# Routing experts by small tables of picks: rows gathered by token number, results added into the residual in memory

## The chip, the cores and the metric

The kernel runs on one core of one Trainium2 chip. The metric is the device time of one execution in microseconds (us); lower is better. Engines are named as in the profile: PE is TensorE, DVE is VectorE, ACT is ScalarE, POOL is GpSimd, and SP is SyncE, which here only issues transfers (DMAs). POOL issues those whose rows are picked by a list of numbers (indirect DMAs).

## The reference

There are 8 sequences of 512 tokens with 256 numbers each (4096 tokens). Four sub-layers each add their result to the residual x: a windowed attention with a SwiGLU block, a mixture of experts, a full attention, and the same mixture of experts again. The change is in the mixture of experts:

```python
        cap = int(K * CAP_FACTOR * ((N + E - 1) // E))       # K = 2, E = 8, N = 4096: cap = 1024
        logits = xf @ gate_w.T
        scores = jax.nn.softmax(logits, axis=-1)
        topv, topi = jax.lax.top_k(scores, K)
        gates = topv / jnp.sum(topv, axis=-1, keepdims=True)
        ...
            loc_in = jnp.cumsum(mask, axis=0) - 1 + offset[None, :]
        ...
        valid = loc < cap
        flat_idx = jnp.where(valid, topi * cap + loc, 0)
        ...
        disp = disp.at[flat_idx.reshape(-1)].add((xf[:, None, :] * w[:, :, None]).reshape(-1, Dm))
        h = jax.nn.relu(jnp.einsum('ecd,ehd->ech', de, fc1_w) + fc1_b)
        eo = jnp.einsum('ech,ehd->ecd', h, fc2_w) + fc2_b
        gathered = eo.reshape(E * cap, Dm)[flat_idx]
        out = jnp.sum(gathered * (gates * w)[:, :, None], axis=1)
```

Each token goes to its best two experts. Its place in an expert is the number of earlier tokens that chose it, first choices of all tokens ahead of second choices; a token whose place is 1024 or more is dropped there.

## The kernel before

The residual stays in SBUF as `y_res`, 32 tiles of 128 tokens. The two mixtures carry the prefixes `m_` and `n_`; the attention between them is `b_`. Each mixture has three blocks in a row, with a barrier of all engines between them.

*Statistics* (`statistics`, L139 to L182): SP issues the loads of the gate, the counting table, the biases and the weights of the first two experts (`m_fc`), while DVE turns the row statistics into mean and 1/deviation.

*Routing* (`route`, L1188). A loop goes over the 8 sequences, two in a turn (buffer c). DVE normalises a sequence (L1256), PE turns it (L1353), ACT copies it out (L1247), PE makes the logits (L1369), and DVE finds the two largest (L1271 to L1281). POOL copies each normalised sequence into `z_all` (L1228). After the loop DVE counts, for all 32 tiles at once, how many earlier tokens chose each expert (L1290 to L1313, with PE's L1380 and L1381 for the sum over partitions), and from it the slots (L1320 to L1331). First the first choices are done and POOL scatters 32 tiles of rows to `slots_in` in memory (L1234, 128 rows of 1 KB each), then the second.

*Experts* (`experts`, L953). There are 16 steps of 512 slots, two for each expert. SP loads a step's rows from `slots_in` (L1010), PE turns them (L1148), DVE splits them in two parts (L1080, L1082), PE multiplies by the first weights (L1165, 48 matmuls), ACT adds the bias and cuts at zero (L1071), PE multiplies by the second (L1177, 32 matmuls), DVE adds the bias (L1111) and SP stores the rows to `slots_out` (L1026). PE turns step n+1 between the two products of step n. DVE splits the next expert's weights (L1089, L1093), which SP reloads when an expert is done (L1004, L1006). When all 16 steps are stored, POOL gathers each token's two results (L1056, 64 indirect DMAs through 8 buffers), and DVE adds each with its weight to `y_res` (L1130). In `m_` DVE also takes each finished tile's row statistics (L124); in `n_` SP stores the result in four pieces (L1042).

At start-up SP fills `slots_in` with zeros (L144, behind the loads). Semaphores set the order everywhere. A `Chain` makes a small DVE operation wait for the one before; in a loop the awaited number is worked out in registers.

## Time and profile before

| | us |
|---|---|
| median of 3 runs | 3156.94 |
| the three runs | 3159.3, 3155.91, 3156.94 |
| span of the profiled execution, first to last instruction | 3159.2 |
| a run's time that fits this span (0.1 over it) | 3159.3 |
| PE busy | 2312.0 (73%) |
| DVE busy | 1414.0 (45%) |
| ACT busy | 733.5 (23%) |
| POOL busy | 419.7 (13%) |

The table says how much each engine works over the whole span, not what it waits for. In a row of the timeline the first number is the start in us from the span's start, the second the time taken, and the square bracket names how long the engine sat idle before and who ended it. "SPq" rows are SP's issues, not the transfer itself. A DMA's time to landing runs from its issue to the arrival of its semaphore. The granted clock is TensorE's as a share of 2.4 GHz.

### The profile page before, as it was taken

The page shows a single profiled execution, that of the slowest core. Times are in us where ns is not written, and L with a number is a line of the kernel's source. Part 1 is how long each engine was busy: PE and PEld are TensorE (multiplying, and loading weights), DVE is VectorE, ACT ScalarE, POOL GpSimd, SP SyncE. Part 2 cuts the span into 40 slices and gives each one's busy share as a digit, 9 for nine tenths or more (in the row PEclk, how much of TensorE's full clock was granted, in tenths as well). Part 3 has the DMA queues.
Part 4 walks back from the last instruction along what each step waited for, and adds up shares of the span by engine and source line. Part 5 has one row for each costly group of instructions (what it writes and reads, how often), then busy time and mean ns, then how long its engine had stood idle before and what let it go on. Part 6 is the DMA issues. An engine that isn't in the chain of part 4 may idle for free. (4 is left out here: it accounts for less than half of the span.)

```text
span 3159.2 us, 35761 instructions
## 1 busy us (share of the span) xinstructions
PE 2312.0 (73%) x12112; PEld 1524.9 (48%) x12112; DVE 1414.0 (45%) x3060; ACT 733.5 (23%) x924; POOL 419.7 (13%) x457
## 2 busy tenths in 40 slices
PE   1678888887998508999940678888889515999970
PEld 0234444454787506888840223333332414888860
DVE  6555555553554302222225677676775321222213
ACT  0012222234111101222200034444446201222210
POOL 3000000001120170000036000000000052000016
PEclk9889999998999558999975689999999657999995
DMA  6534434431000121222113723233330111222214
GB/s 197 86 51 61 62 57 62 61 52 48 15 19 11 65 69 57 85 88 71 60 55 78 120 41 53 45 60 53 61 56 1 69 67 49 93 66 93 67 35 145
DMA packets 165493, 204.24 MB, mean 65 GB/s; under 512 B 15060, under 2 KB 151898, under 8 KB 160864
## 3 DMA queue, kind: packets, MB, share of 16 engines
q1 hardware_dynamic: 151520, 172.68, 24.9%
q0 software_dynamic: 13824, 29.59, 3.3%
q8 instruction: 90, 1.47, 0.2%
q14 instruction: 59, 0.48, 0.1%
HBM read 134.90 MB, written 71.30 MB: 65 GB/s over the span
## 5 line engine op out<-in xcount | busy, mean ns | idle before, releaser
L551 DVE TENSOR_REDUCE b_row_max<-banks 128x1 f32<-128x512 f32 x512 | 331.2, 686 | 97.8 <-PE banks L663 86.3
L472 ACT ACTIVATE b_probs<-banks 128x1024 f32<-128x1024 f32 x256 | 255.6, 1024 | 315.3 <-PE banks L697 312.9
L663 PE MATMUL banks<-b_k_stack,b_q_stack 96*128 96x512 bf16 x512 | 196.4, 412 | 55.6 <-DVE b_row_max L551 53.0
L548 DVE TENSOR_REDUCE a_row_max<-banks 128x2 f32<-128x512 f32 (+1 forms) x256 | 155.7, 622 | 170.7 <-PE banks L658 162.3
L1177 PE MATMUL banks<-n_fc,n_hidT 128*128 128x256 f32 x1024 | 225.3, 381 | 1.5 <-ACT n_hidT L1071 0.9
L1177 PE MATMUL banks<-m_fc,m_hidT 128*128 128x256 f32 x1024 | 225.3, 381 | 1.5 <-ACT m_hidT L1071 0.9
L472 ACT ACTIVATE a_probs<-banks 128x1024 f32<-128x1024 f32 x128 | 129.8, 1024 | 357.2 <-PE banks L691 356.9
L1177 PEld LDWEIGHTS banks<-n_fc,n_hidT 128*128 128x128 f32 x1024 | 193.2, 190 | 31.1 <-ACT n_hidT L1071 5.5
L1177 PEld LDWEIGHTS banks<-m_fc,m_hidT 128*128 128x128 f32 x1024 | 193.2, 190 | 31.1 <-ACT m_hidT L1071 5.5
L1071 ACT ACTIVATE n_hidT<-banks,n_bias 128x512 f32<-128x512 f32 x128 | 88.2, 689 | 420.0 <-PE banks L1165 420.0
L1071 ACT ACTIVATE m_hidT<-banks,m_bias 128x512 f32<-128x512 f32 x128 | 88.2, 689 | 419.4 <-PE banks L1165 419.4
L1165 PE MATMUL banks<-n_rowsT,n_fc_parts 128*128 128x512 f32 x768 | 182.9, 398 | 2.0 <-DVE n_rowsT L1082 2.0
L1165 PE MATMUL banks<-m_rowsT,m_fc_parts 128*128 128x512 f32 x768 | 182.3, 397 | 2.0 <-DVE m_rowsT L1082 2.0
L627 PE MATMUL banks<-a_zT,a_wqk 128*128 128x512 f32 x256 | 142.1, 646 | 49.9 <-DVE a_rows L522 36.3
L663 PEld LDWEIGHTS banks<-b_k_stack,b_q_stack 96*128 96x128 bf16 x512 | 46.4, 98 | 255.1 <-DVE b_row_max L551 227.4
L1165 PEld LDWEIGHTS banks<-n_rowsT,n_fc_parts 128*128 128x128 f32 x768 | 146.2, 190 | 33.0 <-DVE n_rowsT L1082 2.4
L1165 PEld LDWEIGHTS banks<-m_rowsT,m_fc_parts 128*128 128x128 f32 x768 | 145.8, 190 | 32.9 <-DVE m_rowsT L1082 2.4
L697 PE MATMUL banks<-b_q_stack,b_k_stack 99*128 99x512 bf16 x512 | 152.1, 386 | 10.6 <-DMA b_q_stack<-b_maxT 7.4
L718 PE MATMUL banks<-b_probs,b_v_ones 128*32 128x512 f32 x1024 | 140.5, 622 | 0.2 <-ACT b_probs L472 0.2
L930 PE MATMUL banks<-f_zT,f_w_parts 128*128 128x512 f32 x576 | 136.3, 398 | 1.4 <-DVE f_zT L858 1.4
L654 PE MATMUL banks<-a_window_bf,ident_bf 128*128 128x512 bf16 x256 | 103.0, 403 | 35.2 <-DVE a_row_max L548 30.9
L1056 POOL DMA_INDIRECT n_picked<-slots_out,n_gather_at x64 | 65.1, 1017 | 454.7 <-DMA slots_out<-n_rows_out 435.5
(231 smaller groups left out, 3226.8 us busy)
## 6 DMA issues: line engine op xcount, KB each, us to landing
m_fc<-in_fc SPq DMA_DIRECT2D x16, 1024.0 KB, 8.6
n_fc<-in_fc SPq DMA_DIRECT2D x16, 1024.0 KB, 8.3
qk_parts<-a_parts SPq DMA_DIRECT2D x32, 384.0 KB, 2.5
a_q_stack<-qk_parts SPq DMA_DIRECT2D x96, 128.0 KB, 7.2
a_k_stack<-qk_parts SPq DMA_DIRECT2D x96, 128.0 KB, 10.7
qk_parts<-b_parts SPq DMA_DIRECT2D x32, 384.0 KB, 2.5
b_q_stack<-qk_parts SPq DMA_DIRECT2D x96, 128.0 KB, 4.9
b_k_stack<-qk_parts SPq DMA_DIRECT2D x96, 128.0 KB, 8.4
```

The source lines that it names most:

```text
L472: act.activation(probs[:, r % 2, s, :], psum[:, 2 + 2 * (n % 2):4 + 2 * (n % 2), :].rearrange("p a c -> p (a c)"), ACT.Exp, scale=SCALE).t ...
L548: ins = dve.tensor_reduce(row_max[:, i, h:h + 2], scores, AX.X, ALU.max)
L551: ins = dve.tensor_reduce(row_max[:, i, h:h + 1], psum[:, k % 2, :], AX.X, ALU.max)
L627: ins = pe.matmul(bank7, wqk[:, k, col:col + P], zT[:, k, :], start=(k == 0), stop=(k == KD - 1))
L654: pe.matmul(bank, cst["ident_bf"][:], window_bf[:, 0, :], start=True, stop=False)
L663: ins = pe.matmul(bank, q_stack[0:SROWS, s, n % UPT, i * P:(i + 1) * P], k_stack[0:SROWS, s, n % UPT, :], start=True, stop=True)
L697: ins = pe.matmul(bank, k_stack[0:SROWS + 3, s, h, j * P:(j + 1) * P], q_stack[0:SROWS + 3, s, h, :], start=True, stop=True)
L718: ins = pe.matmul(psum[32 * q:32 * q + 32, 6, :], v_ones[:, s, j, 4 * g + q, :], probs[:, n % 2, q, half * SEQ:(half + 1) * SEQ], start=(j ...
L930: ins = pe.matmul(psum[:, 2 + 2 * (m % 2) + n, :], parts[:, w_part, k, m * P:(m + 1) * P], zT[:, z_part, k, :], start=(k == 0 and w_part = ...
L1071: act.activation(hidT[:, m, :], psum[:, 2 + m % 4, :], ACT.Relu, bias=bias1[:, bass.ds(it * 2 + c // 2, 1), m:m + 1].rearrange("p a b -> p ...
L1165: ins = pe.matmul(psum[:, 2 + m % 4, :], fc1_parts[:, e, w_part, k, m * P:(m + 1) * P], rowsT[:, row_part, k, :], start=(k == 0 and w_part ...
L1177: ins = pe.matmul(psum[:, 6 + i // 2, (i % 2) * D:(i % 2 + 1) * D], hidT[:, k, i * P:(i + 1) * P], fc2[:, e, k, :], start=(k == 0), stop=( ...
```

## The change

No row of tokens is scattered any more. In routing SP stores the residual to memory (`y_sum` in `m_`, the output tensor in `n_`; both have 1024 spare rows behind the 4096), and after it each normalised sequence to `z_rows`. DVE finds places and slots of each sequence inside the loop, four tiles at a time, and POOL scatters pairs of 8 bytes (token number, weight) into two tables of 8192 picks, one for first choices, filled from the expert's first slot on, and one for second choices, filled from its last slot back. A first choice wins where both have the slot. A slot without either keeps the number of a spare row.

In the experts block SP loads both tables (`m_picks`), DVE merges them, and POOL gathers each step's 512 rows from `z_rows` by token number. DVE multiplies a finished step by its weights, and POOL adds the rows in memory to `y_sum` or the output (indirect DMAs with an add). The pass of gathers behind the last step is gone; in `b_` the statistics block loads `y_res` back from `y_sum` in four pieces, with DVE taking row statistics as they arrive. At start-up the spare rows (in pieces of 256 bytes) and the four tables (in pieces of 64 bytes) are filled in place of `slots_in`.

The core of the diff; of removed lines most are left out, since the listing above has them:

```diff
             link = Chain(dve, chain)
             for n, (rows, st) in enumerate(rounds):
-                if normalised is not None:
+                if normalised is not None or arrivals[0] is not None:
...
                 sp.wait_ge(scattered, 16 * TOPK * NT)
...
+                for k in range(TOPK):
+                    sp.dma_start(picks[:, k].rearrange("p (e j) c -> p e (j c)", e=NE),
+                                 dram["picks"][k].rearrange("(e p j) c -> p e (j c)", e=NE, p=P)
+                                 ).then_inc(picks_in, 16)
+                with sp.Fori(0, NE // 2 - 1) as it:
+                    for s in range(2):
+                        sp.wait_ge(biased, it * 8 + 4 * s + 6)
+                        load_expert(it * 2 + s + 2, s)
             @block.gpsimd
             def _(pool):
+                def gather_rows(n):
+                    for i in range(TPS):
+                        t = n * TPS + i
+                        pool.indirect_dma_start(
+                            out=rows_in[:, n % 2, i, :], out_offset=None, in_=dram["z_rows"][:, :],
+                            in_offset=bass.IndirectOffsetOnAxis(picks[:, 1, t, 0:1], 0),
+                            bounds_check=NTOK - 1, oob_is_err=False,
+                        ).then_inc(rows_loaded[n % 2], 16)
+                def add_rows(n):
+                    if n and n % 2 == 0:
+                        for s in range(2):
+                            pool.wait_ge(out_added[s], 16 * TPS * (n // 2))
+                    pool.wait_ge(out_ready, n + 1)
+                    for i in range(TPS):
+                        t = n * TPS + i
+                        pool.indirect_dma_start(
+                            out=acc[:, :], out_offset=bass.IndirectOffsetOnAxis(picks[:, 1, t, 0:1], 0),
+                            in_=rows_out[:, n % 2, i, :], in_offset=None, bounds_check=NTOK + PAD - 1,
+                            oob_is_err=True, compute_op=ALU.add,
+                        ).then_inc(out_added[n % 2], 16)
+                pool.memset(rows_in[:], 0.0).then_inc(empty_rows, 1)
+                pool.wait_ge(empty_rows, 1)
+                pool.wait_ge(picked, 1)
+                gather_rows(0)
+                gather_rows(1)
+                for n in range(NSTEP):
+                    if n + 2 < NSTEP:
+                        pool.wait_ge(rows_turned, n * KD + KD)
+                        gather_rows(n + 2)
+                    add_rows(n)
                 for s in range(2):
...
+                        dve.wait_ge(out_added[c % 2], (it * 2 + c // 2) * 16 * TPS)
                         for o in range(2):
                             dve.wait_ge(down_done, n * 2 + o + 1)
                             for i in range(2):
                                 ins = dve.tensor_tensor(rows_out[:, c % 2, 2 * o + i:2 * o + i + 1, :],
                                                         psum[:, 6 + o, i * D:(i + 1) * D].rearrange("p (o d) -> p o d", o=1),
                                                         bias2[:, bass.ds(it * 2 + c // 2, 1), :], ALU.add)
...
+                            ins.then_inc(biased, 1)
+                        dve.wait_ge(biased, n * 2 + 4)
+                        for i in range(TPS):
+                            ins = dve.tensor_scalar(rows_out[:, c % 2, i:i + 1, :], rows_out[:, c % 2, i:i + 1, :],
+                                                    weight_of[:, bass.ds(n * TPS + i, 1)], None, ALU.mult)
+                        ins.then_inc(out_ready, 1)
                 dve.wait_ge(bias_in, 32)
...
                 split_fc1(0, 0, 1)
+                dve.wait_ge(picks_in, 32)
+                dve.tensor_scalar(first_of[:], picks[:, 0, :, 0], float(NTOK), None, ALU.is_lt).then_inc(first_found, 1)
+                dve.wait_ge(first_found, 1)
+                for c in range(2):
+                    ins = dve.copy_predicated(picks[:, 1, :, c], first_of[:], picks[:, 0, :, c])
+                ins.then_inc(picked, 1)
                 turned(0)
                 with dve.Fori(0, NE // 2 - 1) as it:
                     group(it, True)
                 group(NE // 2 - 1, False)
...
+            @block.sync
+            def _(sp):
+                sp.dma_start(acc[0:NTOK].rearrange("(t p) d -> p t d", p=P), x_res[:]).then_inc(acc_in, 16)
+                with sp.Fori(0, NSEQ // 2) as it:
+                    for c in range(2):
+                        b = it * 2 + c
+                        sp.wait_ge(z_normed, b + 1)
+                        sp.dma_start(dram["z_rows"][bass.ds(b * SEQ, SEQ), :].rearrange("(i p) d -> p i d", p=P),
+                                     z[:, c]).then_inc(z_stored[c], 16)
+                for c in range(2):
+                    sp.wait_ge(z_stored[c], 16 * NSEQ // 2 + 16)
+                sp.wait_ge(acc_in, 16)
...
+                pool.iota(meta[:, :, :, 0], [[P, NT], [0, TOPK]], base=0, channel_multiplier=1).then_inc(ids_ready, 1)
+                pool.wait_ge(ids_ready, 1)
+                for b in range(NSEQ):
+                    pool.wait_ge(slots_ready, b + 1)
+                    for i in range(TPS):
+                        for k in range(TOPK):
+                            t = b * TPS + i
+                            pool.indirect_dma_start(
+                                out=dram["picks"][k][:, :],
+                                out_offset=bass.IndirectOffsetOnAxis(scatter_at[:, t, k:k + 1], 0),
+                                in_=meta[:, t, k, :], in_offset=None, bounds_check=NE * CAP - 1, oob_is_err=False,
...
+                PER = 17
...
+                    for i in range(TPS):
+                        ins = dve.max_index(at8[:, i, :], top8[:, i, :], logits[:, i, :])
+                    link(ins)
+                    dve.tensor_tensor(gap[:, 0, :], top8[:, :, 1], top8[:, :, 0], ALU.subtract).then_inc(gap_ready, 1)
+                    choice = at8[:, :, 0:TOPK]
+                    link(dve.tensor_tensor(onehot[:], iota, choice.rearrange("p i (k o) -> p i k o", o=1)
+                                           .broadcast_to((P, TPS, TOPK, NE)), ALU.is_equal))
+                    for i in range(1, TPS):
+                        ins = dve.tensor_tensor(before[:, i], before[:, i - 1], onehot[:, i - 1], ALU.add)
+                        if i < TPS - 1:
+                            link(ins)
+                    ins.then_inc(before_ready, 1)
+                    dve.wait_ge(before_ready, b + 1)
+                    link(dve.tensor_tensor(before[:, TPS], before[:, TPS - 1], onehot[:, TPS - 1], ALU.add))
+                    dve.wait_ge(places_done, b + 1)
+                    link(dve.tensor_tensor(run[:], psum[:, 5, 0:TPS * TOPK * NE].rearrange(
+                        "p (i k e) -> p i k e", k=TOPK, e=NE), onehot[:], ALU.mult))
+                    link(dve.tensor_reduce(loc[:], run[:], AX.X, ALU.add))
+                    link(dve.tensor_scalar(slot[:, 0], loc[:], float(CAP), BIG, ALU.is_ge, ALU.mult))
+                    link(dve.scalar_tensor_tensor(out=slot[:, 1], in0=choice, scalar=float(CAP), in1=slot[:, 0],
+                                                  op0=ALU.mult, op1=ALU.add))
+                    link(dve.tensor_tensor(scatter_at[:, tiles, 0], slot[:, 1, :, 0], loc[:, :, 0], ALU.add))
+                    link(dve.scalar_tensor_tensor(out=scatter_at[:, tiles, 1], in0=slot[:, 1, :, 1],
+                                                  scalar=float(CAP - 1), in1=loc[:, :, 1], op0=ALU.add,
+                                                  op1=ALU.subtract))
+                    link(dve.tensor_copy(before[:, 0], before[:, TPS]))
+                    dve.wait_ge(exp_ready, b + 1)
+                    link(dve.tensor_scalar(gap[:, 2, :], gap[:, 1, :], 1.0, None, ALU.add))
+                    link(dve.reciprocal(gap[:, 3, :], gap[:, 2, :]))
+                    link(dve.tensor_copy(meta[:, tiles, 0, 1].bitcast(F32), gap[:, 3, :]))
+                    dve.tensor_tensor(meta[:, tiles, 1, 1].bitcast(F32), gap[:, 3, :], gap[:, 1, :], ALU.mult
+                                      ).then_inc(slots_ready, 1)
                 def pair(it, more):
                     for c in range(2):
                         b = it * 2 + c
...
                         if more or c == 0:
...
                             normalise(b + 1, 1 - c)
...
+                        routed(b, Chain(dve, chain, PER, b, 1))
+                iota = count_in[:, 2 * P:2 * P + NE].rearrange("p (a b e) -> p a b e", a=1, b=1
+                                                               ).broadcast_to((P, TPS, TOPK, NE))
...
                         pe.wait_ge(zT_ready, b * KD + KD)
                         for i in range(TPS):
                             for k in range(KD):
                                 ins = pe.matmul(psum[:, 4, i * NE:(i + 1) * NE], zT[:, c, k, i * P:(i + 1) * P],
                                                 gate[:, k, :], start=(k == 0), stop=(k == KD - 1))
                         ins.then_inc(logits_done, 1)
+                        pe.wait_ge(before_ready, b + 1)
+                        out = psum[:, 5, 0:TPS * TOPK * NE]
+                        pe.matmul(out, count_bf[:, 0], onehot[:].rearrange("p i k e -> p (i k e)"),
+                                  start=True, stop=False)
+                        pe.matmul(out, count_bf[:, 1], before[:, 0:TPS].rearrange("p i k e -> p (i k e)"),
...
+                fill = [(rows[NTOK:].rearrange("(p j) (c d) -> p (j c) d", p=P, c=4),
+                         zero[:].rearrange("p (o d) -> p o d", o=1).broadcast_to((P, 4 * PAD // P, D // 4)), zeroed)
+                        for rows in (y_sum, a["out"])]
+                fill += [(table.rearrange("(e p j) c -> p e (j c)", e=NE, p=P),
+                          no_picks[:].rearrange("p (o j) c -> p o (j c)", o=1).broadcast_to((P, NE, 2 * TPE)), zeroed) for layer in picks for table in layer]
                 statistics(pr, "sa_", x_res, stats, y_res, stats2, loads=loads + fill, arrivals=x_in)
...
+            return zeroed, 96
...
+        def sum_statistics(loads):
+            shares = 4
+            y_in = [pr.sem(f"y_in{h}") for h in range(shares)]
+            y_rows = y_sum[0:NTOK].rearrange("(t p) d -> p t d", p=P)
+            tiles = [slice(h * NT // shares, (h + 1) * NT // shares) for h in range(shares)]
+            statistics(pr, "sb_", y_res, stats, arrivals=y_in,
+                       loads=[(y_res[:, tiles[h]], y_rows[:, tiles[h]], y_in[h]) for h in range(shares)] + loads)
```

DVE, one sequence of the `m_` routing loop. Before, it normalises four tiles and then has these five steps (the max instructions work on four tiles each):

```order
L1256 TENSOR_SCALAR m_r_z<-y_res,mean,rstd 128x256 x4
L1271 COPY m_r_logits<-banks 128x32
L1274 MAX m_r_top<-m_r_logits 128x8 x4
L1278 MAX_INDEX m_r_at<-m_r_top,m_r_logits 128x8 x4
L1280 COPY m_r_top<-m_r_top 128x8
L1281 CAST m_r_choice<-m_r_at 128x8
```

Now the same place has, from the second maximum on, and four more small steps behind the last of these (`m_r_gap` twice, then `m_r_meta` twice):

```order
L1272 MAX_INDEX m_r_at<-m_r_top,m_r_logits 128x8 x4
L1275 TENSOR_TENSOR m_r_gap<-m_r_top 128x4
L1277 TENSOR_TENSOR m_r_onehot<-m_count_in,m_r_at 128x64
L1280 TENSOR_TENSOR m_r_before<-m_r_before,m_r_onehot 128x16 x3
L1286 TENSOR_TENSOR m_r_before<-m_r_before,m_r_onehot 128x16
L1288 TENSOR_TENSOR m_r_run<-banks,m_r_onehot 128x64
L1290 TENSOR_REDUCE m_r_loc<-m_r_run 128x8
L1292 TENSOR_SCALAR m_r_slot<-m_r_loc 128x8
L1293 SCALAR_TENSOR_TENSOR m_r_slot<-m_r_at,m_r_slot 128x8
L1295 TENSOR_TENSOR m_r_scatter_at<-m_r_slot,m_r_loc 128x4
L1296 SCALAR_TENSOR_TENSOR m_r_scatter_at<-m_r_slot,m_r_loc 128x4
L1300 COPY m_r_before<-m_r_before 128x16
```

So the counting moved from behind the loop into it. POOL, from the `m_` routing to the `b_` attention. Before:

```order
L1228 COPY m_z_all<-m_r_z 128x1024
L1228 COPY m_z_all<-m_r_z 128x1024
L1234 DMA slots_in<-m_z_all,m_scatter_at 8192x256 x64
L1056 DMA m_picked<-slots_out,m_gather_at 128x256 x64
L416 MEMSET b_v_ones 128x128x16
L418 MEMSET b_k_stack 32x16384
```

Now (4 gathers are one step's, and 4 adds too; the pattern goes on to step 15):

```order
L1224 IOTA m_r_meta 128x64
L1231 DMA picks<-m_r_meta,m_r_scatter_at 8192x2 x64
L1041 MEMSET m_rows_in 128x2048
L1021 DMA m_rows_in<-z_rows,m_picks 128x256 x12
L1035 DMA y_sum<-m_rows_out,m_picks 5120x256 x4
L1021 DMA m_rows_in<-z_rows,m_picks 128x256 x4
L1035 DMA y_sum<-m_rows_out,m_picks 5120x256 x4
L1021 DMA m_rows_in<-z_rows,m_picks 128x256 x4
L1035 DMA y_sum<-m_rows_out,m_picks 5120x256 x4
```

The 64 gathers behind the experts are gone, and gathers and adds take turns inside. SP, from the loads of the statistics block on. Before:

```order
L144 DMA m_bias<-in_bias 128x64
L144 DMA m_bias<-in_bias 128x2048
L144 DMA m_fc<-in_fc 128x2048 x4
L1010 DMA m_rows_in<-slots_in 128x4x256 x2
L1010 DMA m_rows_in<-slots_in 128x4x256
L1026 DMA slots_out<-m_rows_out 128x4x256
L1010 DMA m_rows_in<-slots_in 128x4x256
```

Now:

```order
L146 DMA m_bias<-in_bias 128x64
L146 DMA m_bias<-in_bias 128x2048
L146 DMA m_fc<-in_fc 128x2048 x4
L1211 DMA y_sum<-y_res 128x32x256
L1216 DMA z_rows<-m_r_z 128x4x256
L1216 DMA z_rows<-m_r_z 128x4x256
L1007 DMA m_picks<-picks 128x8x16 x2
```

The residual's store stands behind the weights and ahead of every store of a normalised sequence.

## Rows read from the trace of the kernel before

**Rows 1.** The page's head and busy time of each engine, whole span.
```profile
span 3159.2 us, 35761 instructions
PE 2312.0 (73%) x12112; PEld 1524.9 (48%) x12112; DVE 1414.0 (45%) x3060; ACT 733.5 (23%) x924; POOL 419.7 (13%) x457
```

**Rows 2.** Windows: stretch, length, busy PE, PEld, DVE, ACT, POOL; clock, DMA, GB/s.
```profile
1029.00:1097.00 68.00, 40.10 (x192) 38.98 (x192) 23.07 (x150) 10.85 (x17) 8.34 (x8) 0.53 0.15 63
1194.50:1620.20 425.70, 417.44 (x1920) 354.54 (x1920) 95.48 (x160) 88.23 (x128) 0.00 (x0) 0.99 0.20 68
3063.30:3159.20 95.90, 0.00 (x0) 0.00 (x0) 30.82 (x65) 0.00 (x0) 65.08 (x64) 0.52 0.47 137
```

**Rows 3.** Timeline of one turn of the first routing loop; start, us, engine.
```profile
1047.50 1.38 DVE L1256 TENSOR_SCALAR m_r_z<-y_res,mean,rstd 128x256 f32 x4 [1.22 <-issue]
1048.93 1.97 PE L1353 MATMUL banks<-consts,m_r_z 128*128 128x128 f32 x8 [4.81 <-DVE m_r_z L1256]
...
1050.69 3.42 PE L1369 MATMUL banks<-m_gate,m_r_zT 128*128 128x8 f32 x16
1054.15 0.19 DVE L1271 COPY m_r_logits<-banks 128x32 f32<-128x32 f32 x1 [5.27 <-PE banks L1369]
...
1055.82 0.17 DVE L1280 COPY m_r_top<-m_r_top 128x8 f32 x1 [0.16 <-DVE m_r_at L1278]
1056.11 0.17 DVE L1281 CAST m_r_choice<-m_r_at 128x8 uint32 x1
```

**Rows 4.** Timeline, first routing from its first to its last step.
```profile
1028.04 1.70 DVE L1256 TENSOR_SCALAR m_r_z<-y_res,mean,rstd 128x256 f32<-128x256 f32 x5 [1.49 <-PEq L139]
...
1103.50 0.42 DVE L1320 TENSOR_TENSOR m_r_run<-banks,m_r_onehot 128x256 f32<-128x256 f32 x1 [2.24 <-PE banks L1381]
1105.52 0.18 DVE L1330 CAST m_scatter_at<-m_r_slot 128x32 uint32<-128x32 f32 x1
...
L1234 POOL DMA_INDIRECT slots_in<-m_z_all,m_scatter_at x64: 981/982/1114, 1106.7 to 1188.0; - x64
...
1194.53 6.44 SPq L1010 DMA_DIRECT2D m_rows_in<-slots_in  x3
1198.44 1.97 PE L1148 MATMUL banks<-consts,m_rows_in 128*128 128x128 f32 x8 [87.09 <-DMA m_rows_in<-slots_in]
```

**Rows 5.** Landings: the last gather in the chain; the gate table.
```profile
3150.47 3.40 DMA n_picked<-slots_out,n_gather_at
...
m_gate<-in_gate SPq DMA_DIRECT2D x1, 8.0 KB, 1.8
```

**Rows 6.** Timeline, POOL and DVE at once in the first routing.
```profile
1112.07 0.98 POOL L1234 DMA_INDIRECT slots_in<-m_z_all,m_scatter_at  x1 [0.31 <-issue]
1112.59 0.47 DVE L1326 TENSOR_SCALAR m_r_valid<-m_r_loc 128x32 f32<-128x32 f32 x1
```

**Rows 7.** SP's fill of the slots, and DMA rate while weights load.
```profile
12.80 31.15 SPq L144 DMA_DIRECT2D slots_in<-zero  x8
...
1030.00:1035.00 5.00, 4.98 (x32) 4.49 (x30) 1.45 (x3) 2.39 (x4) 1.70 (x2) 0.70 1.01 426
1035.00:1040.00 5.00, 1.06 (x5) 1.06 (x6) 2.93 (x19) 0.00 (x0) 0.94 (x1) 0.64 0.80 336
```

**Rows 8.** Timeline, the two tails after the last matmul.
```profile
1619.40 0.76 DVE L1111 TENSOR_TENSOR m_rows_out<-banks,m_bias 128x256 f32<-128x256 f32 x2 [6.08 <-PE banks L1177]
...
1714.24 0.21 DVE L104 TENSOR_TENSOR mean<-stat 128x32 f32<-128x32 f32 x1 [2.65 <-PEq L67]
...
3062.57 0.75 DVE L1111 TENSOR_TENSOR n_rows_out<-banks,n_bias 128x256 f32<-128x256 f32 x2 [6.08 <-PE banks L1177]
```

**Rows 9.** Timeline, start-up.
```profile
1.23 6.25 SPq L1418 DMA_DIRECT2D a_x_res<-in_x  x4
...
19.89 0.21 DVE L104 TENSOR_TENSOR mean<-stat 128x32 f32<-128x32 f32 x1
...
47.76 0.19 DVE L119 TENSOR_TENSOR rstd<-rstd,tmp 128x32 f32<-128x32 f32 x1
```

More of the change, by code:

```diff
@@ new lines, in route @@
+        onehot = sb("onehot", [P, TPS, TOPK, NE], BF16)
+        before = sb("before", [P, TPS + 1, TOPK, NE], BF16)
+        run = sb("run", [P, TPS, TOPK, NE])
+        loc = sb("loc", [P, TPS, TOPK])
+        slot = sb("slot", [P, 2, TPS, TOPK])
+        gap = sb("gap", [P, 4, TPS])
+        scatter_at = sb("scatter_at", [P, NT, TOPK], U32)
+        meta = sb("meta", [P, NT, TOPK, 2], U32)
+        z_normed, z_turned, zT_ready = pr.sem("z_normed"), pr.sem("z_turned"), pr.sem("zT_ready")
+        z_stored = [pr.sem("z_stored0"), pr.sem("z_stored1")]
@@ L1344, in _ @@
-                link(dve.tensor_tensor(weight[:, 1, :], weight[:, 1, :], small[:, 1, :], ALU.mult))
             @block.tensor
@@ L1376, in _ @@
                 pair(NSEQ // 2 - 1, False)
-                for k in range(TOPK):
-                    pe.wait_ge(before_ready, k + 1)
-                    out = psum[:, 5 + k, 0:NT * NE]
-                    pe.matmul(out, count_in[:, 0:P], onehot[:, k].rearrange("p t e -> p (t e)"), start=True, stop=False)
-                    pe.matmul(out, count_in[:, P:2 * P], before[:, k].rearrange("p t e -> p (t e)"),
-                              start=False, stop=True).then_inc(places_done, 1)
 def build(nc, a):
```

242 lines of the change are left out of this document (59 added, 183 removed).

## The prediction

> **What bounds the kernel now.** I read the page first, then the windows by stage, then the timeline at the ends of the stages. PE is busy for 2312.0 of 3159.2 us [rows 1], so 847 us are left in which it has no work, and the question is where they lie. The windows answer it. In the 16 expert steps PE works 417.4 of 425.7 us at full clock, 26.6 us a step, while POOL does nothing and DVE is at 95.5 [rows 2]. Around them PE stands. From the start of routing to PE's first turn of an expert's rows 170.4 us pass, 1028.04 to 1198.44 [rows 4]: a loop of 69 us in which DVE and PE wait for each other, 9.7 us for the count of all tiles, and 64 scatters on POOL, one each 1.29 us (1106.7 to 1188.0 is 63 of them). The reader is to see in [rows 3] that the loop is one chain: normalise 1.38, turn 1.97, logits to 1054.11, then DVE's maxima to 1056.28, then the next normalise. Behind the experts PE stands again: from 1619.40 to 1714.24 in the first mixture [rows 8], and from 3062.57 to the end in the second, with POOL busy 65.1 of 95.9 us there [rows 2, 8]. So the end of the mixtures is set by POOL's issues and the landings behind them, and the changed parts lie on the path nearly everywhere.
>
> **The change part by part.** All terms are for the profiled execution.
>
> *Routing loop.* Each sequence gets 17 DVE instructions and loses 2. Small ones follow each other at 0.29 us in the loop (1055.82 to 1056.11) [rows 3]; 15 x 0.29 = 4.35. The sum over partitions makes DVE wait for PE. The trace has this only for two f32 products of 256 columns, 2.24 us [rows 4], as an upper end; here they are bf16 and 64 wide, and another DVE step runs meanwhile, so the lower end is nothing; I take 0.4, and 0.25 for the wider operands. That is 5.0 us a sequence. PE does the count's products in order between its logits and the next turn, and DVE normalises only after the whole count, so nothing of it is hidden, except that the last sequence's logits (3.42) now run under the count of the one before. In all 8 x 5.0 - 3.5 = 36.5 us. Unrolled steps are a little shorter; a register step more for the written slots makes up for it.
>
> *A shared port.* In [rows 6] a DVE operation with a single SBUF source takes 0.47 us, where one of the same width takes 0.18 [rows 4]; it ends as POOL's indirect DMA does, at 1113.05. POOL now issues 8 scatters in each sequence, 8 x 1.29 = 10.3 us of about 14, but mostly under PE's work and DVE's waits. I take 0.4 us a sequence, 3 in all; the ends are 0 and 30 (rival 2).
>
> *z waits for the residual's store.* z has two buffers, and normalising sequence 2 now waits until SP's store of sequence 0 has landed. On SP's queue this stands behind 5.4 MB of tables and weights, which moved at 426 and 336 GB/s and were in by about 1039, 11 us into routing [rows 7], and behind the residual, 4.19 MB. The fill of 8.39 MB took 31.15 us, 269 GB/s [rows 7]: 15.6 us at that rate, 9.8 at 426; I take 13. With 1.5 us for the 0.52 MB itself and about 2 to land it is 27 us into routing. DVE would be there at 15: about 7 for the first two normalises, turns and the first logits [rows 3], 8 for a count. So it waits 12 us, once a mixture. The bounds are 8 and 15, or nothing if the queue isn't served in order.
>
> *End of routing.* Slots are ready at 69 + 36.5 + 3 + 12 = 120.5 us, and the 9.7 us of the old count are gone. The first scatter follows 1.2 us later as now (1105.52 to 1106.7), 7 more at 1.29 give 130.7. From the last issue to SP's load were 6.5 us (1188.0 to 1194.53) [rows 4], so the picks are asked for at 137.2. They are 2048 pieces of 64 bytes. The lower end is the gate's table, 1.8 us [rows 5]; the upper one adds the fill's rate, 16384 pieces in 31.15 us or 1.9 ns a piece: 3.9 + 1.8 = 5.7, which I take, since the count of pieces is nearest to it. The weights' split, which stood on the path before, now hides it. Merging is three dependent steps, 1 us, to 144. Four gathers at 1.31 (POOL's present pitch is 1.29 to 1.31) and the last landing, 3.40 [rows 5], give 151.8 at PE's turn. Against 170.4 this saves **18.6 us**, twice: 37.2.
>
> *Expert steps: nothing.* POOL gets 8 issues of 1.3, 10.5 of 26.6 us; a step's gathers are issued two steps ahead behind the adds of the last, about 12 us after PE's second product, and are needed some 37 us after it. DVE gets 1.4 us a step and has 20 idle. Weights are asked for at the same point. If this cover fails, each us is paid 32 times.
>
> *First mixture's tail.* From 1619.40: bias 0.76, four products with weights 1.38 (as four normalises, [rows 3]), then four adds; the fourth is issued at about +4.2. How long an add takes to land isn't in the trace: at least a gather's 3.4 us, at most twice it, since it reads its target too; I take 4.5. That is 1630.3; the change of blocks takes 2.7 as now [rows 8], so 1633. Loading 4 MB back with statistics is what the start-up does, 1.23 to 19.89, 18.7 us [rows 9]. So the block's first small step comes at 1651.7, not at 1714.24: **62.6 us** saved. The 1 MB of weights of `b_` come later too, but are needed only some 20 us on.
>
> *Second mixture's tail.* From 3062.57: 0.75 + 1.38 + 4.3 + 4.5 gives 3073.5, and the end is there: **85.7 us** saved against 3159.2.
>
> *Start-up.* SP's fill now ends at 43.95 under DVE's work to 47.95 [rows 7, 9], 4 us of cover. It has 12288 pieces in place of 16384, 23.4 us at 1.9 ns: nothing. The Trainium skill (DMA: Bandwidth & Descriptors, the table at its head) says that below 512 bytes the DMA engines read, modify and write, and all these pieces are below it. Were each to cost double by that, the fill would end at 59.5 and start-up be 11.5 us later; the rows show no piece below 512 bytes in number, so I keep nothing here.
>
> The sum: 3159.3 - 37.2 - 62.6 - 85.7 = 2973.8 for the profiled execution. The median lies 2.4 us under it: **2971 us**, 185.5 less.
>
> **The rivals.** A measurement of this kernel can tell about 0.2%, 6 us, from no change.
>
> 1. *The forecast* with its bounds: z's wait 8 to 15, picks 2 to 6, adds 3.4 to 6.8, the added DVE steps 4.5 to 5.5 each: 2945 to 3000. Chance 0.70.
> 2. *POOL blocks DVE in the loop.* For it speaks [rows 6]: 0.29 us lost at one meeting. Some 10 of the operations of a sequence have one SBUF source (4 normalises, and copies and scalings in the count). POOL runs 0.98 of each 1.29 us, so one that meets it waits 0.49 on average with chance 0.76, 3.7 us a sequence in place of 0.4, 26 us a mixture: 3024. Against it: normalising comes just before POOL starts, and the two-source operations, which are more than half, show no such stretch. The Trainium skill (SBUF — State Buffer, Who interferes with whom) has this as a rule: copy, cast and scaling with a number can take a port pair shared with GpSimd, and who starts first has it for a whole instruction. By that rule it would be this rival; the row fits it. Chance 0.10.
> 3. *z never waits and the picks are quick:* 2971 - 2 x (12 + 4) = 2939. For it: nothing in the trace shows two large transfers of SP in strict order. Chance 0.12.
> 4. *Weights come late.* Gathers and adds share the DMA engines with the reload of an expert's weights, and DVE's split is late for PE. There are 12 reloads; at 5 us each 3031. Against it: DMA is at a share of 0.20 in the steps [rows 2]. Chance 0.03.
> 5. *Adding in memory is slow, and the kernel slower.* POOL may only issue the adds of an even step when those of the two before have landed. If the engines take more than (26.6 - 5.2) / 4 = 5.4 us for an add of 128 rows, they set the step. All is lost at 5.4 + 185.5 / 128 = 6.8 us an add; at 8 us it is 2971 + 128 x 2.6 = 3304. For it: no add is in the trace. Against it: a plain one lands in 3.4 us with most of that latency, and four overlap. Chance 0.04.
> 6. *The change does not do what it says:* PE waits for gathered rows in each step and eats the gain, 5.8 us x 32, 3157. POOL would have to be 25 us late. Chance 0.01.
>
> **How the numbers follow.** The time is that of case 1. The range, 2930 to 3030, takes in cases 1 to 3, which hold 0.92; case 1 alone would have 2945 to 3000. I keep the wide one since three terms rest on operations not in the trace. Faster: cases 1 to 4, 0.95, less a little for what I don't see: 0.93. Same 0.02, slower 0.05.
>
> **What would show it.** In the new profile: a turn of the routing loop of about 14 us in place of 9, a wait of 12 us ahead of the third normalise, PE's first turn of an expert's rows 152 us after the first normalise, 16 steps of still 26.6 us, the first mixture's reload done 32 us after PE's last product, and the end 11 us after the last product. The prediction is wrong if steps grow by even 1 us, if turns of the loop are nearer 18, or if an add takes more than 7 us to land.

## The result and the profile after

| | before | after |
|---|---|---|
| median of 4 runs, us | 3158.12 | 2991.45 |
| lowest to highest | 3155.91 to 3166.29 | 2985.43 to 2993.14 |
| profiled span | 3159.2 | 2990.9 |
| POOL busy | 419.7 | 619.5 |

The ratio is 0.9467, 95% interval 0.9446 to 0.9489: 167 us less, where 185.5 were forecast. The time lies inside the range. The page's head of the kernel after, which answers to [rows 1]:

```profile
span 2990.9 us, 36426 instructions
PE 2301.8 (77%) x12128; PEld 1519.5 (51%) x12128; DVE 1411.3 (47%) x3210; ACT 741.5 (25%) x944; POOL 619.5 (21%) x575
```

PE has nearly the same work (16 matmuls more) and stands idle 158 us less. The windows after, of the routing loop, the expert steps and the two tails, answer to [rows 2]:

```profile
1029.15:1151.30 122.15, 42.19 (x208) 39.89 (x208) 45.35 (x274) 15.05 (x28) 51.99 (x54) 0.51 0.47 107
1186.00:1606.85 420.85, 417.28 (x1920) 354.40 (x1920) 108.80 (x214) 88.24 (x128) 161.09 (x119) 0.99 0.29 62
1606.85:1642.00 35.15, 0.00 (x0) 0.00 (x0) 12.74 (x38) 1.28 (x1) 6.18 (x4) 0.56 0.58 164
2974.79:2990.90 16.11, 0.00 (x0) 0.00 (x0) 1.90 (x6) 0.00 (x0) 6.21 (x4) 0.65 0.28 33
```

The timeline after, from the first normalise to PE's first turn of an expert's rows, answers to [rows 3, 4]:

```profile
1029.15 1.38 DVE L1255 TENSOR_SCALAR m_r_z<-y_res,mean,rstd 128x256 f32<-128x256 f32 x4 [1.52 <-DVEq L1318]
...
1068.26 0.41 DVE L1255 TENSOR_SCALAR m_r_z<-y_res,mean,rstd 128x256 f32 x1 [26.48 <-DMA z_rows<-m_r_z]
...
1081.56 1.51 DVE L1255 TENSOR_SCALAR m_r_z<-y_res,mean,rstd 128x256 f32 x4 [0.67 <-issue]
...
1132.82 1.39 DVE L1255 TENSOR_SCALAR m_r_z<-y_res,mean,rstd 128x256 f32<-128x256 f32 x4
...
1151.14 0.17 DVE L1305 TENSOR_TENSOR m_r_meta<-m_r_gap 128x4 f32<-128x4 f32 x1
...
1164.73 0.98 POOL L1231 DMA_INDIRECT picks<-m_r_meta,m_r_scatter_at  x1 [0.30 <-issue]
...
1172.58 1.01 SPq L1007 DMA_DIRECT2D m_picks<-picks  x2
1172.58 1.80 POOL L1041 MEMSET m_rows_in<- 128x2048 f32 x1 [6.88 <-POOLq L1207]
1172.68 2.84 DVE L1082 CAST m_fc_parts<-m_fc 128x1024 fp32r<-128x1024 f32 x2 [21.38 <-PEq L1207]
1175.56 2.36 DVE L1086 TENSOR_TENSOR m_fc_parts<-m_fc,m_fc_parts 128x1024 fp32r<-128x1024 f32 x2
1177.84 0.19 DVE L1118 TENSOR_SCALAR m_first_of<-m_picks 128x64 uint32<-128x64 uint32 x1
...
1186.05 1.97 PE L1135 MATMUL banks<-consts,m_rows_in 128*128 128x128 f32 x8 [37.17 <-DMA m_rows_in<-z_rows,m_picks]
```

The reader is to see one bracket above all: 26.48 us in which DVE, and PE with it, wait ahead of the third sequence for the store of the first. In the second mixture the same wait is 27.6 us:

```profile
2434.47 1.38 DVE L1255 TENSOR_SCALAR n_r_z<-y_res,mean,rstd 128x256 f32 x4 [27.59 <-DMA z_rows<-n_r_z]
```

Undisturbed turns of the loop take 12.8 us (1081.56 to 1132.82 are four). The two tails after, which answer to [rows 8]:

```profile
1606.85 0.76 DVE L1104 TENSOR_TENSOR m_rows_out<-banks,m_bias 128x256 f32<-128x256 f32 x2 [6.08 <-PE banks L1164]
1607.65 1.14 DVE L1110 TENSOR_SCALAR m_rows_out<-m_rows_out,m_picks 128x256 f32<-128x256 f32 x4
1609.55 1.55 POOL L1035 DMA_INDIRECT y_sum<-m_rows_out,m_picks  x1 [18.65 <-DVE m_rows_out L1110]
...
1615.10 1.55 POOL L1035 DMA_INDIRECT y_sum<-m_rows_out,m_picks  x1 [0.30 <-issue]
1624.02 5.94 SPq L146 DMA_DIRECT2D y_res<-y_sum  x4
...
1642.02 0.21 DVE L106 TENSOR_TENSOR mean<-stat 128x32 f32<-128x32 f32 x1
...
2974.79 0.76 DVE L1104 TENSOR_TENSOR n_rows_out<-banks,n_bias 128x256 f32<-128x256 f32 x2 [6.08 <-PE banks L1164]
```

Where the 168.3 us between the two spans came from, in us (each stage ends where the next begins):

| stage | before | after | saved | forecast |
|---|---|---|---|---|
| up to the first routing | 1028.0 | 1029.2 | -1.1 | 0 |
| first routing to PE's turn | 170.4 | 156.9 | 13.5 | 18.6 |
| 16 steps to the last product | 421.0 | 420.8 | 0.2 | 0 |
| first tail to the first small step | 94.8 | 35.2 | 59.7 | 62.6 |
| attention between | 757.0 | 752.0 | 5.0 | 0 |
| second routing | 169.8 | 159.3 | 10.5 | 18.6 |
| 16 steps | 421.5 | 421.5 | 0 | 0 |
| second tail to the end | 96.6 | 16.1 | 80.5 | 85.7 |

The 5.0 us of the attention are not the change's: no edit touches that stage, and over the eleven profiles of the kernel after and of its variants below it takes 748 to 756 us in ten and 775 in one.

### The profile page after: what moved, and what is told of

Its sections match the earlier page's. It is cut to its first block and busy times, and to the rows that moved or that the text cites. A ratio compares the mean times of both kernels' runs of the same rounds, so it can differ in the third digit from the quotient of the medians.

```text
span 2990.9 us, 36426 instructions
## 1 busy us (share of the span) xinstructions
PE 2301.8 (77%) x12128; PEld 1519.5 (51%) x12128; DVE 1411.3 (47%) x3210; ACT 741.5 (25%) x944; POOL 619.5 (21%) x575
## 5 line engine op out<-in xcount | busy, mean ns | idle before, releaser
L474 ACT ACTIVATE b_probs<-banks 128x1024 f32<-128x1024 f32 x256 | 255.3, 1024 | 308.4 <-PE banks L699 305.8
L474 ACT ACTIVATE a_probs<-banks 128x1024 f32<-128x1024 f32 x128 | 129.8, 1024 | 357.6 <-PE banks L693 357.4
L1035 POOL DMA_INDIRECT out<-n_rows_out,n_picks x64 | 102.3, 1598 | 248.7 <-DVE n_rows_out L1110 234.1
L1035 POOL DMA_INDIRECT y_sum<-m_rows_out,m_picks x64 | 101.6, 1587 | 245.6 <-DVE m_rows_out L1110 231.0
L443 POOL DMA_DIRECT2D b_q_stack<-b_maxT x24 | 11.7, 493 | 662.2 <-DVE b_maxT L569 662.2
## 6 DMA issues: line engine op xcount, KB each, us to landing
a_k_stack<-qk_parts SPq DMA_DIRECT2D x96, 128.0 KB, 10.9
```

What stands on the lines that cost most here:

```text
L443: pool.dma_start(q_stack[SROWS + k:SROWS + k + 1, c % 2], maxT[k * NH:(k + 1) * NH, :]).then_inc(max_in[c % 2], 16)
L474: act.activation(probs[:, r % 2, s, :], psum[:, 2 + 2 * (n % 2):4 + 2 * (n % 2), :].rearrange("p a c -> p (a c)"), ACT.Exp, scale=SCALE).t ...
L1035: pool.indirect_dma_start(out=acc[:, :], out_offset=bass.IndirectOffsetOnAxis(picks[:, 1, t, 0:1], 0), in_=rows_out[:, n % 2, i, :], in_of ...
```

## The experiments

The first question was the wait. Theory B says that it is the bytes queued ahead of the first z store, theory A that it is the 8-byte scatters, whose first eight are issued from 1042.76 to 1051.87 us, while the residual is still being stored: that transfer lands 37.6 us after its issue at 1028.93.

```profile
y_sum<-y_res SPq DMA_DIRECT2D x1, 4096.0 KB, 37.6
```

This pair of windows of the kernel after raised it: the DMA engines' share rises from 1.09 to 1.52, and the rate falls from 381 to 93 GB/s, a quarter. (The share adds up the times of all packets; these can overlap, so it can pass 1.)

```profile
1044.00:1049.00 5.00, 0.00 (x0) 0.00 (x0) 0.00 (x0) 0.00 (x0) 3.94 (x4) 0.50 1.09 381
1049.00:1054.00 5.00, 0.00 (x0) 0.00 (x0) 0.00 (x0) 0.00 (x0) 2.94 (x4) 0.50 1.52 93
```

**1. The changed kernel again**, as a base on the chip of the next three.

> The changed kernel once more, as the base that the other three share a chip with. Both theories: 2985 to 2995 us; DVE's wait ahead of normalising the third sequence 26 to 28 us in each mixture, the store of the residual landing 35 to 38 us after its issue.

Measured 2989.03 us median of 4 (2985.97 to 2994.97), ratio 0.9461 (0.9427 to 0.9495). The waits were 24.7 and 26.0 us, the first a little under what was expected; the residual landed after 32.2 and 31.6 us, sooner than the expected 35 to 38.

**2. The residual's store last.** In `route`'s SP program:

```diff
-                sp.dma_start(acc[0:NTOK]..., x_res[:]).then_inc(acc_in, 16)
                 with sp.Fori(0, NSEQ // 2) as it:
...
+                sp.dma_start(acc[0:NTOK]..., x_res[:]).then_inc(acc_in, 16)
                 for c in range(2):
```

> The store of the residual is issued behind the eight stores of normalised sequences instead of ahead of them. Theory B (the bytes queued ahead of the first z store make DVE wait: 5.2 MB of weights and biases and 4.2 MB of residual at about 400 GB/s end 25 us behind the start): only the weights are left ahead, the first z store lands near 1041 us, the wait falls from 26.5 to 0 to 3 us, and the routing from the first normalise to PE's first turn from 157 to 131 to 136 us, less what POOL's 64 scatters (1.29 us apart, 82 us in all) need at the end; total 2940 to 2950. Theory A (the 8-byte scatters, which start 13 us after the loop's start, choke the transfers beside them): the wait stays at 15 us or more, since the scatters are as before; total 2965 to 2992.

Measured 2947.06 us (2945.74 to 2951.2), ratio 0.9327 (0.9295 to 0.936), 42 less than run 1. The waits are 1.6 us in both mixtures:

```profile
1045.93 1.89 DVE L1255 TENSOR_SCALAR m_r_z<-y_res,mean,rstd 128x256 f32 x4 [1.60 <-DMA z_rows<-m_r_z]
```

Each routing is 132.3 and 132.5 us long instead of 154.5 and 157.4 in run 1. So the store of the residual must be there for the wait. That alone doesn't refute A: with the store gone from beside the first scatters, they have nothing to choke. Issued at 1113.1 us among the last scatters, the store still takes 23.2 us to land (29.8 in the second mixture), but nothing waits for it there.

**3. The weights last.** The four transfers of `m_fc` go from the statistics block to behind the loop of z stores; the residual stays ahead.

```diff
                                      z[:, c]).then_inc(z_stored[c], 16)
+                for dst, source, sem in weights:
+                    sp.dma_start(dst, source).then_inc(sem, 16)
```

> The first two experts' weights (4 transfers, 4.2 MB) are issued behind the last z store, the residual stays ahead of them. Theory B: 4.2 MB less ahead of the first z store, at 400 GB/s 10.5 us less wait in each mixture, 14 to 17 instead of 26.5; total 2965 to 2975. Theory A: the wait is set by the scatters' stretch from 1043 to 1066 us and hardly moves, 22 us or more; total 2985 or above. Both: the weights still land long before DVE splits them.

Both missed: the waits are 3.2 and 2.6 us:

```profile
1040.89 0.41 DVE L1257 TENSOR_SCALAR m_r_z<-y_res,mean,rstd 128x256 f32 x1 [3.17 <-DMA z_rows<-m_r_z]
```

The median is 2948.93 (2941.51 to 2966.97), ratio 0.9351 (0.9307 to 0.9395). Taking 4.2 MB out of the queue saved 23 us of wait, twice what the bytes explain. The residual now landed after 14.3 us, at about 1039, when the first scatter (1038.70) was only being issued. So it matters whether store and scatters meet.

**4. The scatters late**, which takes the meeting away and leaves all the bytes:

```diff
-                    pool.wait_ge(slots_ready, b + 1)
+                    pool.wait_ge(slots_ready, max(b + 1, 3))
```

> POOL starts its scatters only when the third sequence has its slots, so none is under way while the residual is stored; everything else is as in the changed kernel. Theory A: the residual lands 12 to 20 us after its issue instead of 37.6 and the wait falls to 12 us or less. Theory B: the wait stays within 2 us of 26.5 and the rate from 1049 to 1064 us stays near 100 GB/s. The total says little here, since POOL's 82 us of scatters then start about 66 us after the first normalise at the earliest: their last issue should come some 10 to 20 us later in each mixture, 2990 to 3030 in all.

The waits are 13.6 and 12.3 us, and the residual lands after 24.9 instead of 37.6:

```profile
1059.42 0.41 DVE L1255 TENSOR_SCALAR m_r_z<-y_res,mean,rstd 128x256 f32 x1 [13.55 <-DMA z_rows<-m_r_z]
...
y_sum<-y_res SPq DMA_DIRECT2D x1, 4096.0 KB, 24.9
```

and the rate beside it, in its windows, no longer falls:

```profile
1044.00:1049.00 5.00, 0.00 (x0) 0.00 (x0) 1.18 (x7) 0.00 (x0) 0.00 (x0) 0.50 1.00 353
1049.00:1054.00 5.00, 0.00 (x0) 0.00 (x0) 0.00 (x0) 0.00 (x0) 0.00 (x0) 0.50 1.09 387
```

Both theories hold for half each. The bytes make 13 us of wait (the forecast's 12), the scatters that fall into them 13 more. A's bound of 12 us for the wait is missed by 1.6 and its 12 to 20 us for the residual's landing by 5, B's 24.5 us by 11. Run 3 fits too: without 4.2 MB, 10.5 us at 400 GB/s, the 13.6 us would be 3.1, and 3.2 were measured. The one run took 2988.18 us, just under what was expected, since POOL's last issue came at 1167.09, 134.0 us after the first normalise: 1.6 us sooner than the 135.6 of the kernel after, not 10 to 20 later. What the wait gives back, POOL's queue takes.

**5. Half of the first eight early.** Four scatters go out at once, the other four wait for the third sequence (`if b == 0 and i == 2: pool.wait_ge(slots_ready, 3)`).

> As the changed kernel, but only 4 of the first sequence's 8 scatters go out beside the residual's store; the other 4 wait for the third sequence. Theory A2 (each scatter of 128 pieces of 8 bytes that falls into the store delays it by about the same, (26.5 - 13.6) / 8 = 1.6 us): the wait for the z buffer is 18 to 22 us. Rival T (a few scatters are enough to bring the queues out of step): 24 us or more. Total within 10 us of the changed kernel's, since POOL's later scatters start later.

Waits 19.8 and 22.3 us:

```profile
1063.20 0.41 DVE L1257 TENSOR_SCALAR m_r_z<-y_res,mean,rstd 128x256 f32 x1 [19.83 <-DMA z_rows<-m_r_z]
...
2431.49 1.38 DVE L1257 TENSOR_SCALAR n_r_z<-y_res,mean,rstd 128x256 f32 x4 [22.26 <-DMA z_rows<-n_r_z]
```

They lie between those of 0 scatters (13.6, 12.3) and of 8 (23.6 to 27.7 over the five profiles that keep the order of the changed kernel), so the effect grows with their number. In the first mixture it is 1.6 us for each, as A2 says. In the second, 22.3 lies a little above A2's 18 to 22 and under T's 24: the first four scatters cost 10.0 us there, four more 5.3, so that an equal price for each is not shown. 2995.09 us in one run.

**6. Eight wide scatters.** In place of those eight, as many with 512 bytes a piece into a table of their own:

```diff
...
+                pool.wait_ge(slots_ready, 1)
+                for i in range(TPS):
+                    for k in range(TOPK):
+                        pool.indirect_dma_start(
+                            out=dram["wide"][:, :],
+                            out_offset=bass.IndirectOffsetOnAxis(scatter_at[:, i, k:k + 1], 0),
+                            in_=wide[:, :], ...
+                        ).then_inc(wide_done, 16)
                 for b in range(NSEQ):
-                    pool.wait_ge(slots_ready, b + 1)
+                    pool.wait_ge(slots_ready, max(b + 1, 3))
```

> The real scatters start with the third sequence, as in the run with late scatters, but in the place of the first 8 POOL scatters 8 times 128 pieces of 512 bytes of zeros into a table that nobody reads (work added, none left out). Theory S (it is the smallness of the pieces): 0.5 MB more at 400 GB/s is 1.3 us, so the wait is 13 to 17 us. Rival I (it is POOL's indirect transfers beside a long store, whatever their pieces): the wait is 22 us or more, as in the changed kernel.

Waits 14.2 and 13.9 us, 2985.12 us in one run:

```profile
1053.51 0.41 DVE L1267 TENSOR_SCALAR m_r_z<-y_res,mean,rstd 128x256 f32 x1 [14.20 <-DMA z_rows<-m_r_z]
...
2418.20 1.38 DVE L1267 TENSOR_SCALAR n_r_z<-y_res,mean,rstd 128x256 f32 x4 [13.85 <-DMA z_rows<-n_r_z]
```

Rival I is out, and S's number holds: 1024 pieces of 512 bytes cost the store nearly nothing beyond their bytes, 1024 of 8 bytes cost it 13 us. One thing more differs between the two runs, and no run parts it from the size: neighbouring slots of the picks lie 8 bytes apart in memory, those of the wide table 512. So it may be how close together the pieces land, and not how small they are. The DMA queues of 1041 to 1066 us, first of the kernel after (8-byte pieces), then of this run, show packets, MB and the packets' time as a share of 16 engines' span; they hold nearly the same transfers:

```profile
q1 hardware_dynamic: 4928, 5.09, 117.4%
q0 software_dynamic: 256, 0.01, 2.4%
```

```profile
q1 hardware_dynamic: 4824, 4.87, 55.5%
q0 software_dynamic: 256, 0.52, 5.9%
```

The small pieces themselves are 2.4% of the time. It is SP's packets of 1 KB beside them that take twice as long. The Trainium skill (DMA: Bandwidth & Descriptors, Specifications) says that under 512 bytes a DMA engine reads, modifies and writes; the change of behaviour between 8 and 512 bytes agrees, but that this is why the neighbours slow down is argued, not shown. Nor are pieces under 512 bytes slow in every case: at start-up SP's issues for 12288 of them, 64 and 256 bytes each, take 19.1 us, 1.6 ns a piece, where the 512-byte pieces of before took 1.9.

**7. Plain writes in place of adds**, to price the add (`compute_op=ALU.add` left out).

> The results are written over the rows in memory instead of added to them, so the residual's part and one of the two experts are lost from the output; number, size and place of the transfers are as in the changed kernel. If the add is what makes an issue longer (1.57 us at 1.85 us pitch against 1.00 at 1.30 for a gather), the four issues behind the last step take 2 us less in each tail and each landing falls from 3.9 to 2 to 3 us: tails 2 to 4 us shorter each. If it is the direction (scattered writes of 1 KB) or the bounds check, issues stay at 1.5 us or more and the tails as they are. The wait in routing stays at 25 to 28 us; total 2980 to 2990.

The first and the last add of the second tail, and the landing's median:

```profile
2969.39 0.98 POOL L1035 DMA_INDIRECT out<-n_rows_out,n_picks  x1 [20.95 <-DVE n_rows_out L1110]
...
2973.25 0.98 POOL L1035 DMA_INDIRECT out<-n_rows_out,n_picks  x1 [0.30 <-issue]
out<-n_rows_out,n_picks POOLq DMA_INDIRECT x64, 2.5
```

The kernel after has, for the same rows,

```profile
2977.51 1.55 POOL L1035 DMA_INDIRECT out<-n_rows_out,n_picks  x1 [18.63 <-DVE n_rows_out L1110]
...
2983.08 1.56 POOL L1035 DMA_INDIRECT out<-n_rows_out,n_picks  x1 [0.30 <-issue]
out<-n_rows_out,n_picks POOLq DMA_INDIRECT x64, 3.9
```

The add makes an issue 0.57 us and a landing 1.4 us longer. The tails shrink from 17.2 (1606.85 to 1624.02) to 12.4 us and from 16.1 to 11.5, more than the 2 to 4 expected. Landing is counted from the issue's start. In the second tail three pitches give 3 x 0.57 = 1.7 us, and the last add's landing, 4.1 us against 2.4, another 1.7: 3.4 of the 4.6 us. The rest stays open. 2980.23 us in one run; the waits were 24.6 and 23.6, both under the expected 25 to 28.

**8. The merge ahead of the split.** `split_fc1(0, 0, 1)` moves behind the `copy_predicated`.

> DVE merges the two tables before it splits the first expert's weights. In the changed kernel the picks land at about 1175.7 us and the merge starts at 1177.84, behind a split of 5.2 us; PE's first turn follows the merge by 8.2 us. Theory: the gathers start 2 us earlier, the split (now 3.7 us, with POOL's fill of the row buffers over) ends before PE has turned, so PE's first turn comes 1.5 to 2.5 us earlier in each mixture. Rival: the split then stands between PE's first turn and DVE's split of the turned rows, and nothing is won or up to 1 us lost.

```profile
1178.13 0.44 DVE L1120 COPY_PREDICATED m_picks<-m_first_of,m_picks 128x64 uint32<-128x64 uint32 x2
1178.41 1.29 DVE L1082 CAST m_fc_parts<-m_fc 128x1024 fp32r<-128x1024 f32 x2
1179.53 1.11 POOL L1021 DMA_INDIRECT m_rows_in<-z_rows,m_picks  x1 [2.89 <-DVE m_picks L1120]
1179.73 2.36 DVE L1086 TENSOR_TENSOR m_fc_parts<-m_fc,m_fc_parts 128x1024 fp32r<-128x1024 f32 x2
1180.94 2.05 POOL L1021 DMA_INDIRECT m_rows_in<-z_rows,m_picks  x1 [0.30 <-issue]
...
1187.14 1.97 PE L1135 MATMUL banks<-consts,m_rows_in 128*128 128x128 f32 x8 [34.66 <-DMA m_rows_in<-z_rows,m_picks]
```

From SP's load of the picks (1174.83) to PE 12.3 us instead of 13.5: 1.2, not 1.5 to 2.5. Counted from SP's load, the gathers start 2.2 us sooner (4.70 us behind it instead of 6.87), but the second one takes 2.05 us instead of 1.01 under DVE's split. The whole routing less its z wait is 129.7 and 129.9 us, in run 1 129.8 and 131.4; in the total (2993.35, one run) it isn't to be seen.

**9. Scaling and adding by halves.** DVE scales two tiles as soon as they have their bias, and POOL adds them while PE makes the other two:

```diff
                             ins.then_inc(biased, 1)
-                        dve.wait_ge(biased, n * 2 + 4)
-                        for i in range(TPS):
+                            dve.wait_ge(biased, n * 2 + o + 3)
+                            for i in range(2 * o, 2 * o + 2):
...
-                    pool.wait_ge(out_ready, n + 1)
                     for i in range(TPS):
+                        if i % 2 == 0:
+                            pool.wait_ge(out_ready, n * 2 + i // 2 + 1)
```

> DVE scales the first two tiles of a step as soon as their bias is added, and POOL adds them while PE still makes the other two (a step's halves come 6.83 us apart: 1600.02 and 1606.85 us in the changed kernel). Theory (the tails are bound by POOL's four add issues in a row, 1.85 us pitch): two issues fewer behind the last product and half the scaling, 3.7 + 0.6 = 4.3 us shorter in each tail, 12 to 13.5 instead of 17.2 us in the first mixture and 11 to 12.5 instead of 16.1 in the second; total 7 to 10 us under the changed kernel, 2979 to 2986. Rival (landing of the last add and the block's end bind, whatever is queued ahead): under 2 us a tail. The wait in routing stays at 24 to 28 us.

Tails 12.3 (1608.56 to 1620.88) and 11.9 us (2971.19 to 2983.1), so 4.9 and 4.2 less. Median 2984.06 us of 6 (2977.1 to 2991.7), ratio 0.9439 (0.9413 to 0.9465). In the eight profiles with adds that are not split, the tails are 16.5 to 17.4 and 15.8 to 16.2 us, so the tails settle it; the total points the same way, but its interval overlaps that of the kernel after.

**10. Runs 2, 8 and 9 together.**

> Three edits together: the residual stored behind the z stores, tables merged ahead of the weights' split, and scaling and adding by halves. If they are independent: the 2947.06 us measured with the first alone, less 2 x 1.2 us for the merge, less 2 x 4.3 us for the halves: 2936, range 2930 to 2943. If the halves' adds or the late residual store meet anything on POOL's queue or the DMA engines, the sum falls short: 2943 or above.

2941.13 us median of 6, 2926.68 to 2957.5, ratio 0.9298 (0.9266 to 0.9331): faster than both kernels by more than the intervals, and with run 2 alone (0.9327) not told apart. The waits are 2.3 and 1.8 us, the tails 13.1 and 11.9, as expected; of the routings, 131.2 and 133.0, only the first is shorter than run 2's (132.3 and 132.5), so the merge's 1.2 us aren't to be seen in the second. The profile is of the slowest of the six, and it is long in the attention between, which no edit touches: 775.4 us, 756.2 in run 2's profile, 752.0 in the kernel after. Windows of its middle, of this run and of the kernel after, in which PE has about the same matmuls:

```profile
1904.70:2001.60 96.90, 81.14 (x359) 33.77 (x360) 64.64 (x130) 39.73 (x45) 2.87 (x6) 0.90 0.38 58
```

```profile
1924.00:2018.00 94.00, 78.63 (x363) 32.53 (x361) 65.01 (x132) 39.98 (x45) 2.87 (x6) 0.93 0.41 60
```

The granted clock is 0.90 against 0.93 there, between the levels of 1.2 and 2.4 GHz, and over the six runs the mean clock goes with the time: 0.898 at 2926.68 and 0.890 at 2957.5. What decides it stays open.

## Why the prediction was right, and what it missed

The mechanism was right: PE's pauses around the steps shrank, by 59.7 and 80.5 us in the tails and 13.5 and 10.5 in the routings, and the steps stayed. The gain is 18 us short of the forecast. The stages that the change touches are 21 us short (13.2 in the routings, 8.1 in the tails), and the attention's 5.0 us, which no edit brought, cover a part. Single terms are off by more, in both directions.

- **z's wait, 12 us: the step that failed.** It was 26.5 and 27.6. The store let DVE go on 39.1 us into routing instead of 27, and DVE was there after 12.6 instead of 15. The queue's order and the bytes were right: without the early scatters (run 4) it is 26.4 us, and the waits 13.6 and 12.3. Missed was that the first eight scatters of 8-byte pieces meet the store and halve its pace (runs 4 to 6). The prediction weighed small pieces for the fill at the start and for the load of the picks, not for what scattered ones do to a transfer beside them. Against this term that is 14.5 us more, and 15.6 in the second mixture.
- **The loop, +36.5 us and 3 for the port: too much.** First normalise to slots is 122.15 us, less the wait 95.7, where 108.5 were forecast. DVE's count from the logits' copy to its last step takes 5.7 us (1036.08 to 1041.79) where the maxima took 2.13, so 3.6 more, not 5.0: most small steps follow at 0.2 us, not 0.29, and PE's sum makes DVE wait 0.26. It hid 13 of the 14.5 us above: that the first routing came out only 5.1 us off is luck.
- **The shared port, 0.4 us a sequence.** In run 4, the turn without scatters takes 12.57 us (1072.73 to 1085.30), one with them 13.08 (to 1098.38), 0.5 more; the first of these turns takes 12.76 with scatters in the kernel after, 0.2 more. Rival 2's 3.7 is out.
- **End of routing.** The last scatter is issued 13.4 us behind the last slots instead of 10.2: the last two sequences are ready 6.6 us apart (1144.55 and 1151.14), and POOL needs 10.3 for eight, a backlog that the prediction left out. The picks are asked for after 7.9 instead of 6.5 us. They landed in about 3, not 5.7, so DVE's split (5.2 us beside POOL's fill) was the later one: "hides it" held, with the roles changed. (The prediction's own terms from 144 on, four gathers at 1.31 and 3.40, add up to 152.6 and not to 151.8.)
- **Steps: nothing.** 420.8 and 421.5 us. Adds landed in 3.9 us, under the 5.4 from which rival 5 would begin; rivals 4 and 6 didn't show.
- **Tails.** The scaling was 1.14 us, not 1.38. The adds are issued 1.85 us apart, not 1.3, so the fourth comes at +8.25 us. The text of the forecast says about +4.2, but its sums (1630.3 and 3073.5) hold 4.3 us of issues behind the products, which is +6.4. The last add landed in 4.4 and 4.1 us, for 4.5. Behind that landing 4.5 us pass to the next block's first load, for 2.7, and 3.7 to the end of the program, which the forecast puts at nothing. The block then ends 17.2 us behind the last product instead of 13.6; the reload took 18.0 for 18.7. The second tail is 16.1 for 10.9. Together 8.1 us short.
- **Start-up: nothing**, within 1.1 us, though the fill now has pieces of 64 and 256 bytes. SP is through with its issues at 31.65 us. Had each piece cost double, which the prediction weighed and left out, the fill would have ended at 59.5:

```profile
25.16 6.49 SPq L146 DMA_DIRECT2D picks<-no_picks  x4
```

## What to carry to other kernels

Where many pieces of a few bytes are scattered, look at which large transfer stands in the queues at that time: here the first scatters moved 8 KB in all and doubled the time of the packets beside them, and moving one store behind the loop gave 42 us. In this kernel a wait had its price in bytes ahead of it only as long as no 8-byte scatter mixed in. When a wait is gone, see what the next limit is: in run 4 POOL's row of 64 issues took all of it. At a tail, count what POOL issues one after the other behind the last product, and feed it by halves.

## What the hardware showed that was not expected

- 8 x 128 scattered pieces of 8 bytes beside a running store: 13 us more until it is done; as many pieces of 512 bytes, in a table of 512-byte rows: about 1 us. In windows the rate fell from 381 to 93 GB/s while the engines' share rose from 1.09 to 1.52.
- An indirect DMA that adds: 1.55 us of POOL at a pitch of 1.85, landing 3.9; one that writes: 0.98, 1.29 and 2.5. The Trainium skill (SBUF — State Buffer, Who interferes with whom) says that a DVE operation with two SBUF inputs contends with GpSimd instructions that read SBUF. In run 8 a gather took 2.05 us to issue while DVE subtracted two SBUF sources, for 1.01 in the kernel after: this agrees. The gather before it, which began 0.2 us ahead of the subtraction, took 1.11.
- DVE's cast of two weight halves took 2.84 us beside POOL's fill of the row buffers, and 1.29 us in run 8, where the fill was over. Here a DVE operation was slower while POOL worked, which is what rival 2 expected in the loop.
- The same attention stage took 752 to 775 us in profiles of kernels that share its code, at a granted clock of 0.90 to 0.93 in its middle.
